# Layer 1's expert blocks with the weights stationary and the token rows moving, the hidden rows coming out turned in two chunks of 112

## The diff under test

The weights become the stationary operand in gate_up: four chunks of 112 columns (two of gate, two of up), each times the 128 rows as moving operand, over the two halves of the width. Gate and up then come out turned, as 112 partitions by 4 x 128 elements, and their product is already `hT`. `turn_h`, `keep_hT`, the buffer `h` and its clearing go; `hT` gets a third buffer. Down contracts over two chunks of 112 in place of 128 and 96, and now follows one block behind gate_up, down(b-1), with keep_y(b-1) likewise. The weights' bytes stay the same.

```diff
@@ -2327,7 +2327,7 @@
     ctx = ExitStack()
     semaphores = list(w_loaded)
     W_SLOTS, X_SLOTS, Y_SLOTS, A_SLOTS = 2 * W_SLOTS1, 10, 4, 4
-    GU, HID = 2 * I1, 2 * P
+    GU, IH = 2 * I1, I1 // 2
     DN = C * GU
     with ctx:
         def sb(name, shape, dt=F32):
@@ -2341,9 +2341,8 @@
         w_loaded = w_loaded + [sem(f"w_loaded{n}") for n in range(W_SLOTS1, W_SLOTS)]
         xs = [sb(f"xs{n}", [P, ROW1]) for n in range(X_SLOTS)]
         xT = [sb(f"xT{n}", [P, C, P]) for n in range(2)]
-        gate = [sb(f"gate{n}", [P, I1]) for n in range(2)]
-        h = [sb(f"h{n}", [P, HID]) for n in range(2)]
-        hT = [sb(f"hT{n}", [P, 2, P]) for n in range(2)]
+        gate = [sb(f"gate{n}", [P, 2 * P]) for n in range(2)]
+        hT = [sb(f"hT{n}", [P, 2, P]) for n in range(3)]
         aux = [sb(f"aux{n}", [P, 2, E1]) for n in range(2)]
         pick = [sb(f"pick{n}", [P, 2]) for n in range(A_SLOTS)]
         to = [sb(f"to{n}", [P, 1], mybir.dt.int32) for n in range(A_SLOTS)]
@@ -2352,15 +2351,12 @@
         yk = [sb(f"yk{t}", [P, TOP1, D]) for t in range(TILES)]
 
         xs_loaded = [sem(f"xs_loaded{n}") for n in range(X_SLOTS)]
-        h_set = sem("h_set")
         nowhere_set = sem("nowhere_set")
         x_turned = sem("x_turned")
         x_kept = sem("x_kept")
         scored = sem("scored")
         silu = sem("silu")
         h_ready = sem("h_ready")
-        h_turned = sem("h_turned")
-        h_kept = sem("h_kept")
         down_done = sem("down_done")
         aux_masked = sem("aux_masked")
         picked = sem("picked")
@@ -2421,9 +2417,6 @@
 
         @block.gpsimd
         def _(pool):
-            for n in range(2):
-                ins = nc.gpsimd.memset(h[n][:, I1:HID], 0.0)
-            ins.then_inc(h_set, 1)
             for b in range(BLOCKS1):
                 pool.wait_ge(to_ready, b + 1)
                 pool.wait_ge(y_kept, b + 1)
@@ -2435,20 +2428,11 @@
 
         @block.scalar
         def _(act):
-            def keep_hT(b):
-                act.wait_ge(h_turned, b + 1)
-                if b >= 2:
-                    act.wait_ge(down_done, b - 1)
-                nc.scalar.copy(hT[b % 2][:].rearrange("p c t -> p (c t)"), ps[:, 4 + b % 2, 0:HID]).then_inc(h_kept, 1)
-
             for b in range(BLOCKS1):
                 act.wait_ge(scored, b + 1)
                 if b >= 2:
                     act.wait_ge(h_ready, b - 1)
-                nc.scalar.activation(gate[b % 2][:], ps[:, b % 4, 0:I1], ACT.Silu).then_inc(silu, 1)
-                if b >= 1:
-                    keep_hT(b - 1)
-            keep_hT(BLOCKS1 - 1)
+                nc.scalar.activation(gate[b % 2][0:IH], ps[0:IH, b % 4, 0:2 * P], ACT.Silu).then_inc(silu, 1)
 
         @block.vector
         def _(dve):
@@ -2481,21 +2465,20 @@
             nc.vector.tensor_scalar(nowhere[:], KR[:, R_BLK:R_BLK + BLOCKS1], float(P), K[:, K_PAD:K_PAD + 1], ALU.mult,
                                     ALU.add).then_inc(nowhere_set, 1)
             dve.wait_ge(nowhere_set, 1)
-            dve.wait_ge(h_set, 1)
             keep_x(0)
             for b in range(BLOCKS1):
                 dve.wait_ge(silu, b + 1)
-                if b >= 2:
-                    dve.wait_ge(h_turned, b - 1)
-                nc.vector.tensor_tensor(h[b % 2][:, 0:I1], gate[b % 2][:], ps[:, b % 4, I1:GU], ALU.mult).then_inc(h_ready, 1)
+                if b >= 3:
+                    dve.wait_ge(down_done, b - 2)
+                nc.vector.tensor_tensor(hT[b % 3][0:IH].rearrange("p c t -> p (c t)"), gate[b % 2][0:IH], ps[0:IH, b % 4, 2 * P:4 * P],
+                                        ALU.mult).then_inc(h_ready, 1)
                 if b + 1 < BLOCKS1:
                     keep_x(b + 1)
                 pick_own(b)
                 address(b)
-                if b >= 2:
-                    keep_y(b - 2)
-            for b in range(BLOCKS1 - 2, BLOCKS1):
-                keep_y(b)
+                if b >= 1:
+                    keep_y(b - 1)
+            keep_y(BLOCKS1 - 1)
             for t in range(TILES):
                 if t % 2:
                     dve.wait_ge(odd_sum, t // 2 + 1)
@@ -2522,25 +2505,19 @@
                 pe.wait_ge(x_kept, b + 1)
                 if b >= 4:
                     pe.wait_ge(h_ready, b - 3)
-                for c in range(C):
-                    mm = nc.tensor.matmul(ps[:, b % 4, 0:GU], xT[b % 2][:, c, :], rw[b % W_SLOTS][:, c * GU:(c + 1) * GU],
-                                          start=(c == 0), stop=(c == C - 1))
+                for k in range(4):
+                    for c in range(C):
+                        at = c * GU + k * IH
+                        mm = nc.tensor.matmul(ps[0:IH, b % 4, k * P:(k + 1) * P], rw[b % W_SLOTS][:, at:at + IH], xT[b % 2][:, c, :],
+                                              start=(c == 0), stop=(c == C - 1))
                 mm.then_inc(scored, 1)
 
-            def turn_h(b):
+            def down(b):
                 pe.wait_ge(h_ready, b + 1)
-                if b >= 2:
-                    pe.wait_ge(h_kept, b - 1)
-                for c in range(2):
-                    mm = nc.tensor.transpose(ps[:, 4 + b % 2, c * P:(c + 1) * P], h[b % 2][:, c * P:(c + 1) * P], ident)
-                mm.then_inc(h_turned, 1)
-
-            def down(b):
-                pe.wait_ge(h_kept, b + 1)
                 if b >= 1:
                     pe.wait_ge(y_kept, b)
-                for c, n in enumerate((P, I1 - P)):
-                    mm = nc.tensor.matmul(ps[:, 7, 0:D], hT[b % 2][0:n, c, :], rw[b % W_SLOTS][0:n, DN + c * D:DN + (c + 1) * D],
+                for c in range(2):
+                    mm = nc.tensor.matmul(ps[:, 7, 0:D], hT[b % 3][0:IH, c, :], rw[b % W_SLOTS][0:IH, DN + c * D:DN + (c + 1) * D],
                                           start=(c == 0), stop=(c == 1))
                 mm.then_inc(down_done, 1)
 
@@ -2550,12 +2527,8 @@
                 if b + 1 < BLOCKS1:
                     turn_x(b + 1)
                 if b >= 1:
-                    turn_h(b - 1)
-                if b >= 2:
-                    down(b - 2)
-            turn_h(BLOCKS1 - 1)
-            for b in range(BLOCKS1 - 2, BLOCKS1):
-                down(b)
+                    down(b - 1)
+            down(BLOCKS1 - 1)
     end_program(nc, semaphores)
 
 
@@ -2613,8 +2586,9 @@
 
         e = len(gate)
         gu = np.concatenate([gate, up], axis=2).reshape(e, C, P, 2 * I1).transpose(0, 2, 1, 3).reshape(e, P, -1)
-        dn = np.concatenate([down, np.zeros((e, 2 * P - I1, D), np.float32)], axis=1)
-        return np.concatenate([gu, dn.reshape(e, 2, P, D).transpose(0, 2, 1, 3).reshape(e, P, -1)], axis=2)
+        dn = np.zeros((e, P, 2, D), np.float32)
+        dn[:, 0:I1 // 2] = down.reshape(e, 2, I1 // 2, D).transpose(0, 2, 1, 3)
+        return np.concatenate([gu, dn.reshape(e, P, -1)], axis=2)
 
     def routed(gate, up, down, parts):
 
```

## What the kernel has to compute

```python
logits = jnp.einsum('bsh,eh->bse', x, router_w) + expert_bias
scores = jax.nn.softmax(logits, axis=-1)
top_w, top_idx = jax.lax.top_k(scores, TOP_K)
top_w = top_w / jnp.sum(top_w, axis=-1, keepdims=True)
g = jnp.einsum('bsh,khe->bske', x, gate_proj)
u = jnp.einsum('bsh,khe->bske', x, up_proj)
act = jax.nn.silu(g) * u
out = jnp.einsum('bske,keh->bskh', act, down_proj)
sel = jnp.take_along_axis(out, top_idx[..., None], axis=2)
return jnp.sum(sel * top_w[..., None], axis=2)
```

## Where the time went without the edit

| what | value |
|---|---|
| time, median of 3 runs | 1023.01 us (1016.25 to 1023.55) |
| the profiled execution's own time | 1024.06 us |
| its span | 1022.3 us |
| mean granted TensorE clock | 0.873 of full |
| first gate_up starts, last ends | 847.34 us, 993.13 us |
| last scatter lands | about 1001.6 us |
| 860 to 980 us: granted clock | 1.00 |
| 860 to 980 us: moved by DMA | 38.18 MB, mean 318 GB/s |

### Profiler output for the unedited kernel

One profiled execution on the slowest core, in us unless ns is written; L12 is line 12 of the kernel. 1 busy time (PEld: TensorE's weight loads), 2 busy tenths in 40 slices (PEclk: granted clock), 3 DMA queues, 4 the chain that ended last, 5 costly groups with the idle time before them and its releaser, 6 DMA issues. The chain is left out here.

```text
span 1022.3 us, 13200 instructions
## 1 busy us (share of the span) xinstructions
PE 779.1 (76%) x4289; PEld 489.8 (48%) x4291; DVE 574.5 (56%) x1365; ACT 326.8 (32%) x741; POOL 246.3 (24%) x294
## 2 busy tenths in 40 slices
PE   3576666379999989899426688999888718999990
PEld 1334343258866556566303455555555404655550
DVE  2777867634432212222475799999996353544454
ACT  1223222133323212222133366665665302222220
POOL 1102112060000000000454333544442321333332
PEclk9877787579999999999757799999998658999995
DMA  9250523054505896875301000010123108999936
GB/s 347 84 200 7 205 77 130 2 189 145 205 6 187 302 338 221 286 270 212 94 26 47 1 22 21 25 45 22 45 67 110 47 23 299 317 328 319 328 125 221
DMA packets 52691, 151.90 MB, mean 149 GB/s; under 512 B 6705, under 2 KB 36273, under 8 KB 47377
## 3 DMA queue, kind: packets, MB, share of 16 engines
q1 hardware_dynamic: 47296, 135.99, 37.2%
q0 software_dynamic: 5328, 15.08, 4.0%
HBM read 109.87 MB, written 41.17 MB: 148 GB/s over the span
## 5 line engine op out<-in xcount | busy, mean ns | idle before, releaser
L1161 PE MATMUL ps<-f_rw,f_xT 128*128 128x512 f32 (+1 forms) x276 | 113.3, 534 | 14.5 <-DMA f_rw<-w_routed 13.7
L1082 DVE TENSOR_TENSOR f_rh<-f_gate,ps 128x256 f32<-128x256 f32 (+1 forms) x69 | 26.0, 377 | 138.6 <-ACT f_gate L1020 81.1
L1975 ACT ACTIVATE b_PX<-ps 128x512 f32<-128x512 f32 x128 | 72.8, 597 | 45.2 <-PE ps L2200 43.5
L1703 DVE TENSOR_REDUCE b_smax<-ps 128x4 f32<-128x1024 f32 x64 | 77.7, 1214 | 16.0 <-PE ps L2176 16.0
L1161 PEld LDWEIGHTS ps<-f_rw,f_xT 128*128 128x128 f32 x276 | 51.7, 192 | 47.3 <-issue 23.9
L2430 POOL DMA_INDIRECT y<-f_ys,f_to x47 | 45.2, 962 | 111.2 <-DVE f_ys L2479 108.0
L1020 ACT ACTIVATE f_gate<-ps 128x256 f32<-128x256 f32 (+1 forms) x69 | 24.1, 349 | 139.3 <-PE ps L1161 138.8
L1453 POOL MEMSET b_half<- 128x1 f32 x1 | 0.1, 99 | 269.3 <-POOLq L64 269.3
L2200 PE MATMUL ps<-b_Q,b_Cx 100*128 100x256 f32 x256 | 56.6, 328 | 10.2 <-ACT b_PX L1975 6.4
L1182 PE MATMUL ps<-f_rw,f_rhT 128*128 128x256 f32 x230 | 61.8, 385 | 0.4 <-DVE f_ys L1066 0.4
L2176 PE MATMUL ps<-b_Cx,b_Q 96*128 96x512 f32 x128 | 47.9, 458 | 15.5 <-DVE b_smax L1703 9.6
(11 more groups left out here) (321 smaller groups left out, 1766.6 us busy)
## 6 DMA issues: line engine op xcount, KB each, us to landing
f_rw<-w_routed SPq DMA_DIRECT2D x23, 1920.0 KB, 8.2
rows<-a_blank SPq DMA_DIRECT2D x16, 1152.0 KB
rw<-w_ffn SPq DMA_DIRECT2D x24, 704.0 KB
f_rw<-w_ffn SPq DMA_DIRECT2D x23, 704.0 KB
f_xs<-rows SPq DMA_DIRECT2D x47, 144.0 KB, 5.1
f_yk<-y SPq DMA_DIRECT2D x8, 512.0 KB, 7.0
f_raw<-w_shared SPq DMA_DIRECT2D x10, 384.0 KB
b_Cx<-ctx_parts SPq DMA_DIRECT2D x96, 32.0 KB
```

Of the source, the lines that this page charges most:

```text
L1082: nc.vector.tensor_tensor(rh[u % 2][:, 0:n], gate[u % 2][:, 0:n], ps[:, u % 4, n:2 * n], ALU.mult).then_inc(r_h, 1)
L1161: mm = nc.tensor.matmul(ps[:, u % 4, 0:2 * n], xT[b % 2][:, c, :], rw[b % R_SLOTS][:, off:off + 2 * n], start=(c == 0), stop=(c == C - 1))
L1703: nc.vector.tensor_reduce(smax[t % 2][:, k // C, k % C, :], ps[:, FIRST:FIRST + 2, :].rearrange("p u (g n) -> p (u g) n", g=2), AX, ALU.ma ...
L1975: nc.scalar.activation(PX[g % RING][:].rearrange("p c m -> p (c m)"), ps[:, RETS + G_TURN[g] % 2, :], ACT.Exp, scale=XSC).then_inc(turn_re ...
```

## Forecast, written ahead of the run

The prediction took the loop through PE, ACT and DVE to set the pace alone at 3.27 us a block. Stage +8 and tail -2 gave 1023 + 6 = 1029 us; it predicted 1028 us, range 1017 to 1038.

## Timing with the edit

Run time went up by 0.63%.

The changed kernel takes 1027.98 us (median of 42 runs, 1018.91 to 1034.75) against 1021.32 us (42 runs, 1013.02 to 1032.68) for the kernel before in the same comparison: ratio 1.0063, 95% interval 1.0047 to 1.008. It is slower by 0.6%, about 6.4 us.

The account below looks back on a forecast made before the run.

Parts of the forecast that it names:

- this loop: Gate_up through silu, product and DVE's copy of the next xT to the next gate_up: from 3.00 to about 3.27 us a block.
- gate_up +0.22: In gate_up on PE, 1024 columns move in place of 896: 1.71 us for 1.49, so +0.22 us a block.
- silu and product together +0.05: Silu and product become 256 wide in place of 224, together adding about 0.05 us a block.
- four times as many would keep up at 0.11 us apart: Weight loads in gate_up, four times as often, should keep up: four of this size took 0.53 us before.
- The scatter loop: Address(b) waits for y(b-4), with keep_y behind: a 6.2 us round carries three blocks, not two, about 2.1 us each, from 3.1.
- The rival: PE's queue without turn_h closes the gap before gate_up: 3.0 us a block, kernel at 1016 us; no separate chance given.
- stage +8: Over 47 blocks, the pace rising from 3.10 to 3.27 us adds 8 us.
- tail after the last gate_up -2: The tail behind the last gate_up loses a stage, about -2 us.
- The 318 GB/s of before: Transfers ask for 1 MB a block, 305 GB/s at the predicted pace, under the 318 moved before.

## Afterwards

### Why the prediction was right

**The main cause.** In the changed kernel each block's gate_up waits for DVE's copy of its rows, which stands behind the product of the block before, which waits for silu, which waits for the gate_up before. The change made this loop 0.28 us longer, 3.00 to 3.28 us a block: 0.23 us in gate_up, which moves 1024 columns in place of 896, and 0.05 us in a wider silu and product (256 in place of 224). With only the copy moved ahead of the wait for silu the changed kernel went from 1028.0 to 1003.9 us and from 3.28 to 2.83 us a block. With 112 in place of 128 rows moving through gate_up, so 896 columns again, the pace was 3.11 us and the stage of the 47 blocks 146.3 us long, against 154.8 in the changed kernel and 145.8 in the one before. With down and the scaling of its result two blocks behind gate_up again, as before the change, and only the operands' roles new, the kernel took 1028.3 us and its stage 154.9, at the same 3.28 us a block: the loss comes from the operands' new roles.

**The loop was named and sized.** The prediction named this loop and let it set the pace alone. Predicted 3.27 us a block, measured 3.28. Its terms: gate_up +0.22 predicted, +0.23 measured; silu and product together +0.05, measured +0.05 (from silu's start to the product's 0.39 to 0.42, from there to the copy's 0.31 to 0.33).

**Columns, not weight loads, as the price of gate_up.** The prediction argued from loads of another stage that four times as many would keep up at 0.11 us apart. They lie 0.108 us apart. With 112 in place of 128 columns moving and the same loads the distance fell to 0.098 us and the pace to 3.11. That is 0.17 us less where the column count alone gives 0.21, so at 112 columns the columns are not the whole price; at the change's own 128 this makes no difference of size. The Trainium skill, in "TensorE: Matmul & The Clock Gate", section "LDWEIGHTS (loading the stationary operand)", gives a load in nanoseconds as its columns divided by 1.2; an estimate from that is 93 ns for 112 columns. By that the loads stay just under the 107 ns that 128 moving columns take at the kernel before's rate (1.50 us for 1792), and the trace's 0.108 us agrees; with 112 columns moving as well the two would be about equal, and 0.098 was measured. No run here times a load by itself.

**The scatter loop goes, and pays nothing.** The second loop named ran through the scatter of each result, whose landing DVE awaits. That wait fell from 26.8 us to none. But it had cost the kernel before only 3 us: with six slots for results and addresses in place of four, that kernel's stage was 142.7 us long in place of 145.8, at 2.99 us a block. The changed kernel can't use the room, as its other loop needs 3.28. Against the kernel before without its scatter loop the stage lost 12 us; 9 are seen because the scatter had already cost the other 3.

**What was taken out was off the path.** In the kernel before, the turn of the hidden rows started at 908.80 us and its copy at 909.22, while the loop was at silu (908.78), product (909.17) and the copy of the rows (909.48, to 909.90). The rival was that PE's queue, freed of the turn, would close the gap before gate_up and bring the pace down to 3.0 us; from the start of the copy of the rows to gate_up it is 0.52 us in both kernels. On PE the turn's 0.22 us is matched by gate_up's additional 0.23. With the copy of the rows ahead of the wait for silu, and six slots in the kernel before, the old form runs at 2.81 us a block and the new one at 2.83. The turn was not taken out alone in any run; that it was worth nothing rests on these starts and paces.

**The sum.** Predicted: stage +8, tail after the last gate_up -2. In the traces: stage +9.0 (145.8 to 154.8), tail -1.7 (29.2 to 27.5). Measured +6.4 by the ratio, and 1027.98 us where 1028 was forecast. That the last digit agrees is chance: the sum itself gave 1029 from a base of 1023, the base came out at 1021.3, the stage was 1 us over, and the interval is 3 us wide. The sum also set a pace (3.27) against a mean over the whole stage with its slow start (3.10; in the changed kernel the second gate_up starts 5.08 us after the first); that cost little, as the changed stage's mean is 154.8 / 47 = 3.29 us.

**One number was read too strongly.** The 318 GB/s of before was used as what the transfers can move. It was what the pace asked for: they moved 354 GB/s when the copy was moved ahead of the wait for silu. The forecast did not hang on it, as the changed kernel moved 305, but the expectation for the run with the copy ahead allowed for it, and came out 8 us or more too slow.

### What to carry to other kernels

Before removing instructions from the busiest engine, walk one period of the steady state from its start to its next start and write down which engine holds each part; taking out what isn't on that walk gains nothing, and what is lengthened on it is paid once a block. An engine that reads 98% busy can still wait inside such a loop, and so can one that reads 100%: the kernel before with six slots had PE at 20.00 of 20 us and 2.99 us a block, and went to 2.81 with one DVE copy moved ahead. Here the queue order of one engine was worth more than the change of operands: a copy that needs nothing from silu stood behind a product that does. In the changed kernel that cost 0.45 us a block (3.28 to 2.83), against the 0.28 of the change.

### What the runs showed of the hardware

Matmuls in f32 whose weights are reloaded every 128 columns run at nearly the rate of long ones: 16 instructions of 128 columns lie 0.108 us apart at the full clock (0.84 ns a column), and four of 448 columns take 1.50 us (0.84 ns a column). At 112 columns they lie 0.098 us apart (0.875 ns a column); whether it is the reloads that begin to show there, no run tells apart.

The DMA share says little of what the transfers can still move. It read 0.94 at 325 GB/s in the kernel before, 0.98 at 321 in 20 us of it with six slots, and 0.99 at 354 in the changed kernel with the copy ahead, all in the same stage. A share of 0.98 was not yet a limit.

One thing stays open. The changed kernel with the copy ahead ran 13 to 24 us under the kernel before; its trace shows 11.6 of them in the stage and 0.4 in the tail, and the rest has no cause found.
